# Later weights issued from ScalarE's queue one in four slots, from slot 24, instead of together before slot 0

**Profile.** How to read it: one execution, slowest core, us unless ns; L and a number is a source line. 1 busy time by engine, 2 the same in 40 slices (tenths; PEclk the granted TensorE clock), 3 DMA queues, 4 the chain that set the end, 5 groups by cost and what they waited for, 6 DMA issues and landing times.

```text
span 1328.2 us, 30592 instructions
## 1 busy us (share of the span) xinstructions
PE 1214.7 (91%) x9884; PEld 989.8 (75%) x9884; DVE 925.7 (70%) x2791; ACT 803.5 (60%) x1629; POOL 710.7 (54%) x1279
## 2 busy tenths in 40 slices
PE   2999999998887789999999899999999999989996
PEld 1777777777665567777777799898677777769896
DVE  5789999989777788888995222125788888635553
ACT  3567777766665366666666556564666666655452
POOL 4355555565331146777777531332677775445553
PEclk9899999998987789999998899999899999979998
DMA  4687777525665445554451777787565666355773
GB/s 108 183 230 230 222 224 205 130 69 150 177 168 160 119 122 130 132 133 125 130 128 57 210 225 236 240 262 216 139 156 146 149 157 147 81 156 160 218 203 102
DMA packets 208291, 216.94 MB, mean 163 GB/s; under 512 B 46403, under 2 KB 157507, under 8 KB 208132
## 3 DMA queue, kind: packets, MB, share of 16 engines
q1 hardware_dynamic: 191088, 193.49, 54.1%
q0 software_dynamic: 6304, 14.43, 3.9%
q10 hardware_dynamic: 10740, 7.06, 1.7%
HBM read 126.90 MB, written 85.46 MB: 160 GB/s over the span
## 4 chain that ended last, share of the span: by engine, by line
PE 65%; DVE 12%; SPq 6%; issue 5%; ACT 4%; DMA 3%; POOL 2%; ACTq 1%; POOLq 0%; DVEq 0%
PE scores L619 6%; PE weights L1573 6%; PE values L709 5%; PE weights L673 5%; PE scores L1831 4%; PE weights L678 4%; PE weights L1847 4%; PE values L716 3%; PE scores L1557 3%; SPq L475 3%; PE scores L628 3%; DVE negmax L1014 3%; DMA windows<-parts 2%; PE tokens L648 2%; PE tokens L582 2%
## 5 line engine op out<-in xcount | busy, mean ns | idle before, releaser
L1170 POOL TENSOR_SCALAR_AFFINE_SELECT probs<-probs 128x256 f32<-128x256 f32 (+1 forms) x576 | 279.6, 491 | 227.0 <-ACT probs L859 224.3
L859 ACT ACTIVATE probs<-weights 128x512 f32<-128x512 f32 x448 | 264.7, 598 | 121.4 <-PE weights L673 88.4
L1014 DVE TENSOR_REDUCE negmax<-scores 128x4 f32<-128x512 f32 x384 | 261.4, 686 | 84.2 <-PE scores L619 80.8
L619 PE MATMUL scores<-keys,queries 128*128 128x512 f32 (+1 forms) x384 | 185.7, 486 | 6.0 <-issue 1.6
L859 ACT ACTIVATE probs<-weights,keybias 128x512 f32<-128x512 f32 x192 | 131.4, 688 | 64.0 <-PE weights L673 47.7
L673 PE MATMUL weights<-queries,keys 104*128 104x256 f32 x768 | 159.9, 291 | 0.7 <-issue 0.3
L673 PEld LDWEIGHTS weights<-queries,keys 104*128 104x128 f32 x768 | 140.5, 195 | 22.6 <-issue 3.6
L1018 DVE TENSOR_REDUCE negmax<-scores 128x2 f32<-128x512 f32 (+1 forms) x192 | 130.9, 685 | 28.8 <-PE scores L625 19.2
L678 PEld LDWEIGHTS weights<-queries,keys 104*128 104x128 f32 x768 | 114.8, 195 | 10.2
L709 PE MATMUL values<-probs,v 128*32 128x256 f32 x1536 | 108.1, 401 | 3.4 <-POOL probs L1170 3.4
L678 PE MATMUL weights<-queries,keys 104*128 104x128 f32 x768 | 110.1, 268 | 0.0
(11 more groups left out here) (285 smaller groups left out, 2745.5 us busy)
## 6 DMA issues: line engine op xcount, KB each, us to landing
windows<-parts SPq DMA_DIRECT2D x192, 192.0 KB
queries<-windows SPq DMA_DIRECT2D x64, 384.0 KB
hidden_room<-in_m_w SPq DMA_DIRECT2D x78, 256.0 KB, 3.0
out_room<-in_m_w SPq DMA_DIRECT2D x78, 256.0 KB, 3.2
keys<-windows SPq DMA_DIRECT2D x192, 96.0 KB
routed_rows<-zeros SPq DMA_DIRECT2D x64, 256.0 KB, 3.7
windows<-parts SPq DMA_DIRECT2D x64, 120.0 KB
expert_rows<-probs ACTq DMA_DIRECT2D x46, 128.0 KB, 3.3
```

What stands on the lines that cost most here:

```text
L619: i = pe.matmul(bank[:], queries[0:rows, s, t * P:(t + 1) * P], keys[0:rows, s::S4, half * P:(half + 1) * P], start=True, stop=True)
L859: act.activation(probs[:, n % RING], weight_banks[n % 2][:], ACT.Exp, scale=SCALE, **bias).then_inc(exp_done.sem, 1)
L1014: i = dve.tensor_reduce(most[:, part, s, :], bank[:].rearrange("p (a k) -> p a k", k=P), AX.X, ALU.max, negate=True)
L1170: pool.affine_select(out=block, in_=block, compare_op=ALU.is_ge, fill=0.0, base=0, pattern=[[0, heads], [1, P]], channel_multiplier=-1).th ...
```

**Timings so far.**

| | before |
|---|---|
| median of 3 runs | 1329.07 us (1325.83 to 1333.23) |
| profiled execution, its own time | 1329.9 us |
| its span | 1328.2 us |
| TensorE (PE) busy | 1214.7 us, 91% |
| VectorE (DVE) busy | 925.7 us, 70% |
| ScalarE (ACT) busy | 803.5 us, 60% |
| GpSimd (POOL) busy | 710.7 us, 54% |
| ScalarE by fortieths, tenths busy | 3567777766665366666666556564666666655452 |
| chain of waits that ended last | PE 65%, DVE 12%, SPq 6%, issue 5%, ACT 4%, DMA 3%, POOL 2%, ACTq 1% |

**Reference program.**

```python
x = _layernorm(x + _L0_attn_ref(x, Wq, bq, Wk, bk, Wv, bv, gamma, beta))
x = _layernorm(x + _L0_xattn_ref(x, ctx_768, mask_BxS_bk0, Wq, Wkv))
x = _layernorm(x + _L0_ffn_ref(x, ...))
# in _L0_ffn_ref, for l in range(2), B, S, D, E, K = 16, 256, 128, 8, 2:
    x = x + _attn(_ln(x, ln1_w[l], ln1_b[l]), wq[l], wk[l], wv[l], wo[l], bq[l], bk[l], bv[l], bo[l])
    h = _ln(x, ln2_w[l], ln2_b[l])
    moe = _token_moe if l % 2 == 0 else _seq_moe    # top 2 of 8 experts, per token, then per sequence
    x = x + moe(h, gate_w[l], gate_b[l], e_w1[l], e_b1[l], e_w2[l], e_b2[l])
```

**Patch.**

`act_late` begins in slot 24 with rank 3 rather than in slot -13 with rank 2. It issues one load in four slots, where it issued four in each slot. The loads, their queue, their semaphore and the wait on it are the same.

```diff
         def act_late(act):
-            for n, (dst, src) in enumerate(late):
+
+            for dst, src in late:
                 act.dma_start(dst, src).then_inc(sem_late_dma, 16)
-                if n % 4 == 3:
-                    yield
+                yield from rest(4)
...
         def act_setup_stages(act):
-            return [(-30, 0, act_first(act)), (-15, 2, act_ones(act, 0)), (-13, 2, act_late(act)), (-3, 2, act_ones(act, 1)),
-                    (1, 2, act_ones(act, 2))]
+            return [(-30, 0, act_first(act)), (-15, 2, act_ones(act, 0)), (-3, 2, act_ones(act, 1)), (1, 2, act_ones(act, 2)),
+                    (24, 3, act_late(act))]
```

**After the run.** Run time went down by 0.61%.

Over 22 runs each, the kernel after took 1321.31 us in the median (1313.22 to 1329.05) and the kernel before 1330.18 us (1319.15 to 1335.23). The ratio is 0.9939, 95% interval 0.9922 to 0.9955: 8.1 us less by the ratio, 6.0 to 10.4 by its interval (0.0061, 0.0045 and 0.0078 of 1330.18). The two medians lie 8.9 us apart.

A forecast was written before the change was run, and what follows sets the result against it. TensorE was taken to bound nearly all of the span except the first fortieth, delayed partly by ScalarE's loads. 1329.07 - 7.2 (start) + 0.7 (moved issues) gave about 1322.5 us, range 1318.5 to 1327.

The forecast's parts named there:

- The copy at about 16.05 us: Start, ScalarE: with the loads gone, it copies the second item's transpose 8.0 us earlier than 24.07 us.
- The third clearing of keys ends at 25.3 us, the first scores start near 24.9, the first maximum near 26: Start, VectorE and TensorE: clearing ended at 33.34 before; scores also need the first item's keys; first maximum was at 33.26.
- the 7.2 of the prediction: Start of the kernel, up to the first maximum: gains about 7.2 us.
- 3 us of landing: First item's keys: last store said to be issued at 21.90 us, some 3 us to land, as another SyncE load.
- The gain at the start moves the end by as much, since TensorE is full behind it: First maximum to kernel end: TensorE stays full, so the end moves by the start's about 7.2 us.
- 6.5 forecast: Whole kernel: 7.2 us gained at the start less 0.7 us for the moved issues.
- The moved issues cost 0.7 us: Slots 24 to 116, ScalarE: 24 issues of 0.45 us run beside exponentials; cost 0 to 2 us, likeliest 0.7.
- The rival, each issue delaying TensorE by its length (about 1334 us): Moved issues: TensorE waits through two banks only; 24 x 0.5 = 12 us, less 7.2; no chance of its own given.

The follow-up runs named there:

- three variants of the kernel: Kernel after with loads four per slot from slot 24 (ratio 0.9964), one in four slots from slot -13 (0.993), or each load issued twice (0.9911).
- all six kernels: Kernel before (1330.18 us), kernel after (1321.31), and kernel after with burst at slot 24 (1327.22), spacing from slot -13 (1323.49), ScalarE held (1328.38), each load twice (1320.3).

**Why the prediction was right.**

The main cause of the measured outcome: 24 loads issued one after another in ScalarE's stream (10.48 to 24.03 us) held its copy of the second item's transpose until 24.07 us, though TensorE had finished the transpose at 16.04. Spaced out, the copy came at 16.08, the first score maximum 7.0 us earlier and the first stored result 7.4 us earlier (80.2 for 87.6 us), and the kernel's time fell by 8.1 us (ratio 0.9939, interval 0.9922 to 0.9955). Putting 9 us of other work into ScalarE's stream at that place, with no load in flight, brought the first store back to 87.2 us and the ratio to 0.9987.

- **The copy at about 16.05 us.** Measured 16.08. Holds.
- **The third clearing of keys ends at 25.3 us, the first scores start near 24.9, the first maximum near 26.** Measured 25.35 (21.88 + 3.47), 25.00 and 26.26. The step that mattered was to look for what ends the wait next: the free ScalarE gave 8.0 us, but the first item's keys land only at 24.95 us, so 7.0 of it came through there. In three variants of the kernel in which the copy came at the same time, the maximum came at 25.30, 25.48 and 25.62, so this place gives 7.0 to 8.0 us from one execution to the next; the 7.2 of the prediction lies at the low end. That the scores met the forecast to 0.1 us is partly luck. The prediction added 3 us of landing to the end of SyncE's row of four transfers (21.90 us; they read the keys back from DRAM and are no stores), while the row that the 3 us come from counts from the start of an issue. The last of the four started at 21.05 us and landed 3.90 us later in this trace, and 2.93, 3.12 and 3.15 us after its start in the three variants.
- **The gain at the start moves the end by as much, since TensorE is full behind it.** It held through the first stage: 7.4 us at the first store, 7.2 us at the first read of the next stage. Behind that, a single pair of traces can't show it. The part from the last residual read of the third stage to the end has the same instructions on every engine in all six kernels and took between 608.8 and 617.4 us; in the two profiled executions the lead had shrunk to 2.1 us at 712 us and to 0.9 us at the end. Only the 22 runs of each kernel show that it arrives: 8.1 us by their ratio, with 6.5 forecast.
- **The moved issues cost 0.7 us.** No run shows such a cost; this term was set too high, if anything. Its grounds were loosely read: the 24 issues took 0.32 to 0.96 us each in their row and not 0.45 us throughout, about 0.34 us once they stood alone, and seven of them, not four, began while ScalarE's key copy ran (11.17 to 14.77 us; it took 3.60 us with them and without). TensorE was busy 98.94 of the 100 us from 80 to 180 us both before and after, and with every load issued twice the first stage took 170.8 us from first store to next stage, as in the kernel before (171.0 in the kernel after), and the kernel took 1320.3 us. It is less than half of the 1.6 us between the gain forecast and the gain measured, and the interval of 6.0 to 10.4 us covers both gains.
- **The rival, each issue delaying TensorE by its length (about 1334 us).** It was wrong for issues that stand alone. For issues in a row it was right that they delay TensorE, not in its sum of 12 us: with the 24 deferred to slot 24 but still four to a slot, TensorE waited 4.0 us for ScalarE, its granted clock averaged 0.76 and not 1.00 from 46 to 67 us, and the first store fell back by 6.7 us, to 86.9 us.

What the prediction left open is which half of the change does the work. The spacing is enough: with the loads begun where they had stood (slot -13) but one in four slots, the first store came at 79.5 us and the ratio was 0.993 (interval 0.9897 to 0.9962). With the loads deferred but four in a slot, it was 86.9 us and 0.9964 (interval 0.9934 to 0.9994): the first store says that nearly all was lost, while the time can't tell this kernel from the kernel after.

On how an issue can cost nothing or all of its length: in the trace an issue of 0.33 us ran inside an activation of 0.48 us, while four in a row (0.33, 1.08, 0.79 and 0.93 us) left ScalarE's engine empty. The Trainium skill, "Perfetto Trace Analysis", section "DVE / Act Engine Instruction (TENSOR_ADD, Activation, etc)", says that an activation is pushed into a wait queue, after which the sequencer is ready for the next instruction; its section "DMA Instruction — HWDGE (DVE, Sync)" says that the sequencer is free for the next instruction only at the end of the issue. The traces agree with the second: the activation behind the four issues began 0.04 us after the last had ended. With the first they agree in that the issue ran while the activation did. They don't show an issue running ahead while the activation before it still waits: that activation had been waiting 0.73 us for TensorE, and the issue began 0.01 us after its start.

Left open: why the same instructions take 608.8 to 617.4 us behind the third stage. TensorE's mean granted clock there was 0.97 in the shortest and 0.95 in the longest, and over the 22 runs of the kernel after the time tends to go the same way, from 1313.22 us at 0.967 to 1325.37 us at 0.950. Which of the two is cause isn't shown. Open too is the stretch ahead of it: from the first read of the second stage to the last residual read of the third the kernel before took 455.8 us and the five others 458.6 to 461.0. One trace of each can't say whether a part of the lead is lost there.

**What to carry to other kernels.**

Loads that nobody needs soon should be spread one at a time through an engine's stream, between instructions that keep the engine itself busy. Where they begin matters less than that they don't stand in a row in front of an instruction that another engine waits for. An idle time before an instruction that the profile puts down to issue, with a solid row of DMA issues of the same engine in it, is the sign to look for; then see which other wait (here the keys' landing) would end next, as it caps the gain.

**What the runs showed of the hardware.**

- The length of an issue depends on its neighbours: a 128x128 load among the 24 took 0.33 to 0.35 us when issued alone and 0.45 to 1.08 us behind another issue in a row. SyncE issued its own transfers in the same stretch; whether these lengthened the longest ones wasn't separated.
- A short stall was paid twice here. TensorE's granted clock was still 1.00 (2.4 GHz) from 54 to 56 us, in the work behind a first wait of 2.32 us. It fell in a second wait of 1.66 us and was 0.50 (1.2 GHz) from 58 to 66 us, though TensorE was busy throughout; from 67 us on it was 1.00 again. The same pair of matmuls took 0.40 us ahead of the waits and 0.63 us behind them.
- A kernel's time moved by 1.2% from run to run (1313.22 to 1329.05 us over 22 runs of the kernel after), so a gain of 0.6% is seen in one trace only at early places, and at the end only over many runs.
